# The first block's recurrence moved against its coupling cycles, in an eight-batch transformer kernel, and a bank of its own for the last output projection

## The edit

The projections Wk, Wv and Wr and their copies go from places 37 to 42 of `block0` to places 10 to 19, among the small net on the mean. The coupling cycles begin at places 19, 29 and 44 (before: 17, 27 and 51). The chain of the recurrence goes to places 36 to 52 and the third cycle, which waited for its end, now begins at 44 beside it. So that both can run, the first two cycles write their intermediates to parts of `ff` and the third to `k_c`, `v_c`, a part of `ff` and `top`. All that comes behind starts six places earlier (`SECOND` 55, `OUT0` 78; before 61 and 84). Half c of the front uses bank 7 - c and no longer 6 + c. In the layers, the last of the eight output projections writes to bank 3 and does not wait for the sum that empties bank 4. The arithmetic is the same.

```diff
+        cn_bufs = (ff[:, 0, :], ff[:, 1, 0:HALF], ff[:, 1, HALF:T], ff[:, 2, :])
+
+        def cn_buffers(cy):
+
+            return cn_bufs if cy < 2 else (k_c, v_c, ff[:, 1, HALF:T], top)
...
-        WKV0 = 37
-        CYCLE_AT, SECOND, OUT0 = (17, 27, WKV0 + 14), WKV0 + 24, WKV0 + 47
+        CYCLE_AT, SECOND, OUT0 = (19, 29, 44), 55, 78
...
             def turn4(c, tiles):
...
-                    last = nc.tensor.transpose(ps[:, 6 + c, i * P:(i + 1) * P], tiles(4 * c + i), ident)
+                    last = nc.tensor.transpose(ps[:, 7 - c, i * P:(i + 1) * P], tiles(4 * c + i), ident)
...
+                for c in range(2):
+                    yield from place.until(10 + c)
+                    pe.wait_ge(xn_c.sem, xn_c.at(b, c + 1))
+                    pe.wait_ge(mixed.sem, mixed.at(b, c + 1))
+                    product(w("wk"), z_c, c).then_inc(k_ps.sem, 1)
                 yield from place.until(12)
-                pe.wait_ge(xn_c.sem, xn_c.at(b, 2))
+                pe.wait_ge(k_sb.sem, k_sb.at(b, 1))
                 pe.wait_ge(mean_done.sem, mean_done.at(b, 1))
                 mm(ps[0:64, 7, 0:1], w("gc1"), mean_c[:, :], start=True, stop=True).then_inc(gc_ps.sem, 1)
+                yield from place.until(13)
+                pe.wait_ge(k_sb.sem, k_sb.at(b, 2))
+                mm(ps[:, 6, :], w("wv"), z_c[:, cols(0)], start=True, stop=True).then_inc(v_ps.sem, 1)
                 yield from place.until(14)
                 pe.wait_ge(gc_sb.sem, gc_sb.at(b, 1))
                 mm(ps[:, 7, 1:2], w("gc2", 64), g1[0:64, :], start=True, stop=True).then_inc(gc_ps.sem, 1)
+                yield from place.until(15)
+                pe.wait_ge(v_sb.sem, v_sb.at(b, 1))
+                product(w("wv"), z_c, 1).then_inc(v_ps.sem, 1)
                 yield from place.until(16)
                 pe.wait_ge(gc_sb.sem, gc_sb.at(b, 2))
                 mm(ps[:, 7, 2:3], w("gc3", 32), g2[0:32, :], start=True, stop=True).then_inc(gc_ps.sem, 1)
+                yield from place.until(17)
+                pe.wait_ge(v_sb.sem, v_sb.at(b, 2))
+                product(w("wr"), z_c, 1).then_inc(r_ps.sem, 1)
+                yield from place.until(18)
+                pe.wait_ge(gc_sb.sem, gc_sb.at(b, 3))
+                product(w("wr"), z_c, 0).then_inc(r_ps.sem, 1)
...
-                            if cy == 2:
-                                pe.wait_ge(wkv[c].sem, wkv[c].at(b, 15))
-                            elif cy:
+                            if cy:
                                 pe.wait_ge(cycle[c].sem, cycle[c].at(b, 3 * cy))
                             else:
-                                pe.wait_ge(xn_c.sem, xn_c.at(b, c + 1))
-                                pe.wait_ge(mixed.sem, mixed.at(b, c + 1))
-                                if c:
-                                    pe.wait_ge(gc_sb.sem, gc_sb.at(b, 3))
+                                pe.wait_ge(r_sb.sem, r_sb.at(b, 2))
...
-                yield from network((0, 1))
-                for c in range(2):
-                    yield from place.until(WKV0 + c)
-                    pe.wait_ge(cycle[c].sem, cycle[c].at(b, 6))
-                    product(w("wk"), z_c, c).then_inc(k_ps.sem, 1)
-                for c in range(2):
-                    yield from place.until(WKV0 + 2 + c)
-                    pe.wait_ge(k_sb.sem, k_sb.at(b, c + 1))
-                    product(w("wv"), z_c, c).then_inc(v_ps.sem, 1)
-                for c in range(2):
-                    yield from place.until(WKV0 + 4 + c)
-                    pe.wait_ge(v_sb.sem, v_sb.at(b, c + 1))
-                    product(w("wr"), z_c, c).then_inc(r_ps.sem, 1)
-
-                yield from network((2,))
+                yield from network(range(CYCLES))
...
-                    if i:
+                    if 0 < i < NT - 1:
                         pe.wait_ge(y_tile.sem, y_tile.at(li, i))
                     for hp in range(PAIRS):
-                        last = mm(ps[:, 4, 0:P], wo[:, hp, :], o_ring[:, i % 2, hp, :], start=(hp == 0), stop=(hp == PAIRS - 1))
+                        last = mm(ps[:, 3 if i == NT - 1 else 4, 0:P], wo[:, hp, :], o_ring[:, i % 2, hp, :], start=(hp == 0), stop=(hp == PAIRS - 1))
...
+                    act.wait_ge(k_ps.sem, k_ps.at(b, c + 1))
+                    fn(k_c[:, cols(c)], ps[:, 7 - c, :], ACT.Copy).then_inc(k_sb.sem, 1)
...
+                for n, c in enumerate((1, 0)):
+                    yield from place.until(18 + n)
+                    act.wait_ge(r_ps.sem, r_ps.at(b, n + 1))
+                    fn(r_c[:, cols(c)], ps[:, 7 - c, :], ACT.Tanh, scale=0.5).then_inc(r_sb.sem, 1)
+                def network(cy):
+                    at, (k_n, v_n, a_n, e_n) = CYCLE_AT[cy], cn_buffers(cy)
+                    for c in range(2):
+                        yield from place.until(at + 1 + c)
+                        act.wait_ge(cn_ps.sem, cn_ps.at(b, 10 * cy + c + 1))
...
+                    if cy == 2:
                         for c in range(2):
+                            fn(z_c[:, cols(c)], z_c[:, cols(c)], ACT.Tanh, bias=dv("half_u"), scale=0.5).then_inc(wkv_gate.sem, 1)
+                    for c in range(2):
+                        yield from place.until(at + 3 + c)
+                        if cy == 2:
+                            act.wait_ge(wkv[0].sem, wkv[0].at(b, 11))
...
+                def recurrence_exps(c):
+                    tables(ACT.Ln)
...
+                yield from network(0)
+                yield from network(1)
+                for at, step_of, c in ((37, recurrence_exps, 0), (38, recurrence_exps, 1), (40, recurrence_ln, 0), (41, recurrence_ln, 1),
+                                       (43, recurrence_exps2, 0), (44, recurrence_exps2, 1)):
+                    yield from place.until(at)
+                    step_of(c)
+                yield from network(2)
...
+                yield from network(0)
+                for at, c in ((36, 0), (37, 1)):
+                    yield from place.until(at)
+                    recurrence_top(c)
+                yield from network(1)
+                for at, step_of, c in ((39, recurrence_sum, 0), (40, recurrence_sum, 1), (42, recurrence_parts, 0), (43, recurrence_parts, 1),
+                                       (44, recurrence_values, 0), (45, recurrence_values, 1), (51, recurrence_out, 0), (52, recurrence_out, 1)):
+                    yield from place.until(at)
+                    step_of(c)
+                yield from network(2)
...
-                    tt(tile, tile, ps[:, 4, 0:P], ALU.add).then_inc(y_tile.sem, 1)
+                    tt(tile, tile, ps[:, 3 if i == NT - 1 else 4, 0:P], ALU.add).then_inc(y_tile.sem, 1)
...
```

More of the change, by code:

```diff
@@ L398, in product @@
                 def product(lhsT, rhs, c):
-                    return mm(ps[:, 6 + c, :], lhsT, rhs[:, cols(c)], start=True, stop=True)
+                    return mm(ps[:, 7 - c, :], lhsT, rhs[:, cols(c)], start=True, stop=True)
                 for c in range(2):
@@ L439, in network @@
                                 lo = c * HALF + q * 256
-                                last = mm(ps[q * 64:(q + 1) * 64, 6 + c, 0:256], w("cn2"), k_c[:, lo:lo + 256], start=True, stop=True)
+                                last = mm(ps[q * 64:(q + 1) * 64, 7 - c, 0:256], w("cn2"), k_n[:, lo:lo + 256], start=True, stop=True)
                             last.then_inc(cn_ps.sem, 1)
@@ L446, in network @@
                                 at_p = c * 64 + h * 32
-                                last = mm(ps[at_p:at_p + 32, 6 + c, 256:HALF], cn3_low[:, :] if h else w("cn3")[:, 0:32],
-                                          v_c[:, c * 256:(c + 1) * 256], start=True, stop=True)
+                                last = mm(ps[at_p:at_p + 32, 7 - c, 256:HALF], cn3_low[:, :] if h else w("cn3")[:, 0:32],
+                                          v_n[:, c * 256:(c + 1) * 256], start=True, stop=True)
                             last.then_inc(cn_ps.sem, 1)
@@ L454, in network @@
                             for h in range(2):
-                                last = mm(ps[:, 6 + c, h * 256:(h + 1) * 256], cn4_half[rows, h, :], aa[rows, 0:256], start=True, stop=True)
+                                last = mm(ps[:, 7 - c, h * 256:(h + 1) * 256], cn4_half[rows, h, :], a_n[rows, 0:256], start=True, stop=True)
                             last.then_inc(cn_ps.sem, 1)
@@ L502, in block0 @@
                         pe.wait_ge(kc_sq.sem, kc_sq.at(b, 2 * j + c + 1))
-                        last = mm(ps[:, 6 + c, :], w("wcv")[:, j * P:(j + 1) * P], relus[j][:, cols(c)], start=(j == 0), stop=(j == 3))
+                        last = mm(ps[:, 7 - c, :], w("wcv")[:, j * P:(j + 1) * P], relus[j][:, cols(c)], start=(j == 0), stop=(j == 3))
                     last.then_inc(vv_ps.sem, 1)
@@ L525, in block0 @@
                     for i in range(4):
```

(91 more changed lines are left out.)

56 lines of the change are left out of this document (11 added, 45 removed).

## The program it belongs to

```python
for b in range(8):                      # x: 8 batches x 1024 tokens x 128 channels, f32
    xn = layernorm(x)
    s = rwkv(xn)                        # h = ln(xn); z = token-shift mix of h; k, v, r = z@Wk, z@Wv, z@Wr
                                        # wkv = running weighted mean of v over tokens, weights exp(k)
                                        # x1 = xn + sigmoid(r)*wkv; then channel mix (Wck, relu^2, Wcv, Wcr)
    g = out = xn                        # three coupling cycles:
    for _ in range(3):                  #   t = sigmoid(gelu(gelu(gelu(out@w1)@w2)@w3)@w4)
        out = out + (c0 + ar3 * t) * twist(out)       # c0 from a small net on the token mean of xn
    x = x + s * silu(out)
    y = layernorm(x)
    s = phase_attention(y)              # cos/sin of projected phases, full softmax over 1024 keys
    for l in range(2):                  # two layers: local window attention (8 heads of 64) and gated MLP
        y = y + wo(local_attention(y)); y = y + mlp(layernorm(shift(y)))
    x = x + s * silu(y)
```

## The kernel as it stood

| | |
|---|---|
| time, median of 3 | 3128.87 us (3126.89 to 3129.8) |
| profiled execution: time / span | 3128.99 / 3127.2 us |
| mean granted TensorE clock | 0.897 |
| busy: PE / DVE / ACT / POOL | 78% / 63% / 56% / 28% |
| table loads of ScalarE at L783 | 158, 202.7 us in all |
| chain that ended last | PE 45%, DVE 20%, issue 17%, ACT 12%, POOL 4% |
| groups of front work, TensorE L399 (projections and `cn1`) | 256 x 659 ns |

### Its profile

One profiled execution on the slowest core, in us unless ns is written; L12 is line 12 of the kernel. 1 busy time (PEld: TensorE's weight loads), 2 busy tenths in 40 slices (PEclk: granted clock), 3 DMA queues, 4 the chain that ended last, 5 costly groups with the idle time before them and its releaser, 6 DMA issues.

```text
span 3127.2 us, 44946 instructions
## 1 busy us (share of the span) xinstructions
PE 2449.9 (78%) x16656; PEld 1461.4 (47%) x16656; DVE 1975.8 (63%) x3475; ACT 1760.5 (56%) x2969; POOL 862.6 (28%) x452
## 2 busy tenths in 40 slices
PE   4588787886878868887788777887788887878877
PEld 2255354553545535455354443544445444454544
DVE  5546676576755767467674676736767377772755
ACT  4446556465555645566455665646655475553644
POOL 0114151141502315033150322404233041420532
PEclk9799898998989989998899988999888998889989
DMA  2001000110001001000010100001010010100110
GB/s 71 0 25 29 14 21 13 35 26 18 19 11 39 23 18 30 18 22 23 21 26 18 25 23 21 23 18 25 22 25 20 18 28 19 25 19 21 33 28 16
DMA packets 49467, 72.69 MB, mean 23 GB/s; under 512 B 6480, under 2 KB 23248, under 8 KB 48976
## 3 DMA queue, kind: packets, MB, share of 16 engines
q1 hardware_dynamic: 49232, 69.57, 8.7%
HBM read 33.90 MB, written 4.19 MB: 12 GB/s over the span
## 4 chain that ended last, share of the span: by engine, by line
PE 45%; DVE 20%; issue 17%; ACT 12%; POOL 4%; SPq 0%; DVEq 0%; DMA 0%; ACTq 0%; POOLq 0%
PE ps L547 6%; PE ps L399 5%; PE ps L668 4%; PE ps L559 3%; PE ps L630 3%; PE ps L675 3%; ACT big L783 3%; PE ps L642 3%; PE ps L620 2%; PE ps L585 2%; PE ps L586 2%; ACT L783 2%; POOL work L1545 2%; DVE den L1405 2%; PE ps L503 2%
## 5 line engine op out<-in xcount | busy, mean ns | idle before, releaser
L783 ACT ACTIVATE big<-ps 128x512 f32<-128x512 f32 x896 | 495.2, 596 | 491.5 <-PE ps L585 163.0
L1549 POOL TENSOR_TENSOR work<-work,big 128x1024 f32<-128x1024 f32 x128 | 303.8, 2374 | 1436.2 <-DVE big L1385 1426.6
L1545 POOL TENSOR_TENSOR work<-work,rden 128x1024 f32<-128x1024 f32 x128 | 245.7, 1920 | 665.2 <-DVE rden L1407 665.2
L1390 DVE TENSOR_REDUCE ssq<-big 128x16 f32<-128x1024 f32 x128 | 155.1, 1212 | 159.2 <-ACT big L783 158.8
L1553 POOL TENSOR_TENSOR work<-work,rn 128x1024 f32<-128x1024 f32 x128 | 249.4, 1948 | 10.0
L642 PE MATMUL ps<-ff,layer_w 128*128 128x128 f32 x1024 | 167.5, 315 | 78.4 <-DVE y L1412 62.3
L668 PE MATMUL ps<-work,mlp_w 128*128 128x512 f32 (+1 forms) x384 | 205.3, 669 | 25.3 <-ACT work L783 24.6
L642 PEld LDWEIGHTS ps<-ff,layer_w 128*128 128x128 f32 x1024 | 153.9, 224 | 119.3 <-issue 110.6
L1405 DVE TENSOR_REDUCE den<-work 128x8 f32<-128x1024 f32 x128 | 155.8, 1217 | 83.2 <-ACT work L783 82.9
L783 ACT ACT_TABLE_LOAD x158 | 202.7, 1283 | 2.8
L630 PEld LDWEIGHTS ps<-big,v_shift 128*64 128x64 f32 x2048 | 143.1, 147 | 110.4 <-issue 109.5
(11 more groups left out here) (214 smaller groups left out, 5352.1 us busy)
## 6 DMA issues: line engine op xcount, KB each, us to landing
v_shift<-v_win SPq DMA_DIRECT2D x240, 128.0 KB, 2.3
layer_w<-in_layers SPq DMA_DIRECT2D x64, 256.0 KB, 3.3
mlp_w<-in_mlps SPq DMA_DIRECT2D x16, 533.0 KB, 3.7
x_in<-in_x SPq DMA_DIRECT2D x8, 512.0 KB, 4.7
out<-work SPq DMA_DIRECT2D x8, 512.0 KB, 3.7
big<-in_table SPq DMA_DIRECT2D x1, 2048.0 KB, 9.9
front_w<-in_front SPq DMA_DIRECT2D x1, 1408.0 KB, 5.6
work<-in_mask SPq DMA_DIRECT2D x1, 256.0 KB, 4.0
```

The lines of the kernel that those rows point to most:

```text
L783: return nc.scalar.activation(out, in_, func, **more)
L1545: add(p, p, each(rden[:, i % 2, :], P), ALU.mult).then_inc(p_norm.sem, 1)
L1549: add(rot[:, i % 2, :], rot[:, i % 2, :], rot_sin, ALU.add).then_inc(rot_sum.sem, 1)
```

## On the chip

The edit saved 1.2% of the run time.

The changed kernel takes 3090.86 us (3088.43 to 3092.45, 4 runs); the kernel before took 3127.88 us in the same session (3126.59 to 3129.8, 4 runs). The ratio is 0.988, with a 95% interval from 0.9863 to 0.9898: 37 us faster, where 94 were forecast. The profiled execution took 3092.45 us, its span is 3090.3 us, the mean granted clock 0.903 (before 0.897).

The account below looks back on a forecast made before the run. Bound by the order of work, not one engine: 95 us saved in seven turns, 8 in the serial first front, 2.6 in the last batch; of 105 us nine tenths survive, giving 3035 us, between 2975 and 3105.

Parts of the forecast that it names:

- the gain of the moved front in each turn: Per turn: gains of 3, 5, 4, 4 and 4 us against 9 us; with the bank's 2.6, net 13 to 14 us.
- The wait before the k projection: At place 37, PE waits for the second cycle's last addition; moving the projection away saves 3 us a turn.
- The first layer's tail and the second layer's start: Recurrence steps go behind the first tail's normalisation: 5 us; third cycle's end no longer holds PE at second layer's start: 4.
- Three table loads fewer in a turn: Merged Gelu and Ln pieces in both layers' tails save about three loads of 1.28 us each: 4 us.
- The phase reductions out of the second tail: Reductions and Sin loads leave the second tail, where ACT waits 5.22 us; 4 of some 8 us counted.
- The costs: Six copies and six projections enter first slots, one more slot's table is touched, a tail holds a whole cycle: 9 us.
- The bank: In each layer the last output projection no longer waits for the bank: about 1.3 us a layer, 2.6 a turn.
- The first front: The serial front before the first turn saves 8 us, once.
- the last batch: After the seven turns, the last batch saves 2.6 us.
- The forecast's strongest way to the slower side: New handshakes in full slots hold PE 3 us in each of six; turn grows 4 us, 3155 us; slower: chance 0.08.

## Afterwards

### Why the forecast missed

The change makes the kernel 37 us faster (ratio 0.988), where 94 were forecast. The main cause of the measured gain is not the moved front but the bank: with the last output projection in its own bank and nothing else changed the kernel took 3078.0 us, 50.8 faster than the 3128.8 beside it. With the front moved and the bank left alone it took 3120.0 us, 8.8 faster.

The step that failed is the gain of the moved front in each turn. The forecast took 20 us for it: three waits of TensorE (3, 5 and 4 us), the phase reductions (4) and three table loads (4); against 9 us of costs it left 11 us a turn. With the front moved and the bank left alone the second turn took 382.28 us, before 382.32. The stretches that became shorter give 8.4 us and those that became longer take 8.3. So the costs had about the forecast size and the gains less than half. TensorE's waits in a turn add up to 77 us before and 79 in the changed kernel: they were moved and not removed. The kernel's time lies inside the forecast range (2975 to 3105 us) by luck, since the bank was worth more than its term; without it the 3120 us lie outside.

- **The wait before the k projection, forecast at 3 us: it came back.** The k projection moved away, but the recurrence's exponentials on ScalarE came to the same slot, ahead of the layer's copies, and wait for VectorE themselves. TensorE waits 4.82 us there where it waited 3.41. (The forecast took TensorE to do no work from 684.40 to 689.23 us; it had 32 more matmuls there, from 684.71 to 685.81.)
- **The first layer's tail and the second layer's start, forecast at 5 and 4 us.** TensorE's wait for the first tail's normalisation fell from 8.1 to 3.5 us, about as forecast. But all three waits lie between the first layer's eighth slot and the second layer's second. This stretch takes 83.7 us where it took 92.8. Of these 9.1 us the bank alone gives 2.2; the moved front alone gives 7.2, and not 12.
- **Three table loads fewer in a turn, forecast at 4 us.** The count is right: 34 loads of 1.28 us in the second turn before, 31 after. What they are worth is part of the same stretches and was not separated.
- **The phase reductions out of the second tail, forecast at 4 us.** With the front moved alone that tail is 0.3 us shorter, and with the bank alone 3.9 although the reductions are in it. They cost the same in the slots: from 857.01 to 864.60 us they stand before the layer's `top_s` reduction, and TensorE idles 4.78 us before its next output projection, which needs what VectorE works out behind it. With the phase part and the third cycle back at their old places, and the bank kept, the second layer's slots took 80.5 us and not 83.7, and the kernel 3087.1 us, no slower than the changed one.
- **The costs, forecast at 9 us a turn.** With the front moved alone the slot that got the k projections takes 15.0 us instead of 11.2, since TensorE waits 5.3 us for `z_c` before it may run the layer's own projections (4.8 in the changed kernel). The second layer's slots take 84.4 us instead of 80.5. The largest single wait that is new stands there: 5.72 us for the channel mix's `z_c`, in every one of the seven turns. With the third cycle and all behind it at the old places no turn has it. Part of the loss is also a pair of Tanh pieces that now falls on both sides of a slot's border: three table loads of 1.28 us at 793.03, 795.45 and 801.45 us, where two served before. What share each has was not separated.
- **The bank, forecast at 1.3 us a layer, 2.6 a turn: too small, and this error helped the forecast.** Alone it is worth 6.85 us in the second turn, 375.5 against 382.3 us; on top of the moved front 3.4 us, and 29.1 us in the whole kernel. The sum that frees the bank stood in VectorE's queue behind the front's phase reductions, so TensorE idled 5.63 us, ran the eight matmuls at half its speed (2.05 us against 1.06, granted clock 0.50 against 1.00), and VectorE waited 2.23 us for the result. Not all of this was on the path, for it sums to almost 9 us and the tail became 3.9 us shorter. And part of the gain is the clock's: in the tail's MLP the four matmuls behind the wait took 3.62 us and take 1.88 with the bank of its own.
- **The first front, forecast at 8 us, and the last batch, 2.6 us.** They gave 9.6 and 6.2 us. In the last batch the bank alone gives 4.2, the moved front alone 0.6.

On top of the bank the move costs time. The spans of the profiled executions are 3075.0 us with the bank alone and 3090.3 for the changed kernel (12.8 us apart by the medians of the times). In these 15.3 us, 9.3 are gained in the first front and 1.9 in the last batch, 6.0 are lost in the first turn and 3.4 in each of the next six. The forecast's strongest way to the slower side, new handshakes in full slots that hold TensorE, came about as far as its costs say; only the bank kept the kernel well ahead.

**The clock is a second hand in these numbers.** With the k projections issued behind the second slot's projections, the first slot went back from 15.5 to 11.65 us, so that the wait was indeed the cause of its loss. Yet the kernel became 15.7 us slower than the changed one. TensorE's waits in the second to the eighth slot stayed the same (11.8 us, before this edit 11.7), but it was busy for 72.7 us instead of 66.3 with the same matmuls, at a granted clock of 0.91 and 0.86 where it had been 1.00 and 0.96. So this loss is almost all the clock's. The same shows without any edit in the kernel with the third cycle behind the recurrence: the second layer's tail takes 62.84 us in every second turn and 60.56 in the others, with the same instructions, at a clock of 0.81 and 0.86. Why the clock falls in the one case and not in the other was not tested.

The changed kernel's own tail of 63.0 us, against 60.6 with the bank alone, is another matter: TensorE is busy for 43.8 and 43.2 us there, but its waits add up to 19.2 us against 17.3.

### What to carry to other kernels

A wait in the profile for an engine that only has to empty a buffer is worth removing by itself and first: here three lines gave more than the whole rearrangement. But its idle time does not say what it is worth. The profile named 62.3 us and the bank of its own gave 50.8; with the front moved, it named 7.6 and the bank gave 29.1; in the last batch 0.9 us were named and 4.2 gained. Look at what the freeing engine has in its queue before the freeing instruction, and at the matmuls behind the wait, which may run at the lower clock.

When two streams share the engines in a fixed order, a piece that is moved brings its waits and its table loads to the new place, on every engine that it uses: here the wait of a projection went away and the exponentials of the moved recurrence put a longer one in its place. Before moving a piece, look where each of its handshakes falls in a slot. Before calling a longer stretch the work of a new wait, compare TensorE's waits, its busy time for the same matmuls and the granted clock; and look at more than one turn.

### What the runs showed of the hardware

VectorE's additions of 128x512 with both inputs in SBUF take 0.69 us when GpSimd rests, and up to 2.12 us beside it. VectorE and GpSimd after, at the end of the first cycle:

```profile
648.80 2.12 DVE L1273 TENSOR_TENSOR xn<-xn,ff 128x512 f32<-128x512 f32 x1
650.84 0.67 DVE L1269 TENSOR_TENSOR ff<-ff,ps 128x512 f32<-128x512 f32 x1
651.55 1.68 DVE L1273 TENSOR_TENSOR xn<-xn,ff 128x512 f32<-128x512 f32 x1
```

```profile
647.79 2.57 POOL L1569 TENSOR_TENSOR work<-work,big 128x1024 f32<-128x1024 f32 x1 [1.54 <-DVE big L1405]
650.44 2.23 POOL L1573 TENSOR_TENSOR work<-work,rn 128x1024 f32<-128x1024 f32 x1
```

Each addition to `xn` ends 0.56 us after a GpSimd instruction (650.92 after 650.36, 653.23 after 652.67), while the product between them, which reads one input from PSUM, takes its usual 0.67 us with GpSimd busy. TensorE's wait of 4.1 us at the second cycle holds 1.4 us of this (2.12 less 0.69). The two operations before the new wait of 5.7 us show the same: 2.60 and 2.27 us at 763.51 and 766.15, with GpSimd busy from 763.49 to 767.87, and 0.47 and 0.75 us for the other half right behind, when GpSimd rests. The Trainium skill, page "SBUF — State Buffer", section "SBUF: two separate sides", says that a VectorE operation with two SBUF inputs and a GpSimd operation that reads SBUF take one port pair as an exclusive lock, and that the one that comes second waits for the whole instruction of the other. The trace agrees in all three rows: both additions end behind a GpSimd instruction that began before them, and the product with one input in PSUM is not held up. An estimate of such additions from rows without GpSimd beside them is too low by up to 1.4 us each.

The eight matmuls of an output projection took 1.06 us when others stood right before them (granted clock 1.00), and 2.05 us after TensorE had been idle for 5.63 us (granted clock 0.50). That is the step between the two levels of its clock, 2.4 and 1.2 GHz. So a wait can also cost time in the matmuls behind it. Turns with the same instructions can differ with the clock: in one kernel they took 378.6 and 375.75 us in alternation.
